# Graph attention with residual and layer norm: mask and split x turned by DMA in place of TensorE

## The chip, the cores and the metric

One core of one Trainium2 chip runs the whole kernel. The time is the device time of one execution in microseconds; the median of three executions before the change is 1922.2 us (1920.47 to 1922.7). Engines are named as the profile names them: PE (TensorE; PEld is its weight load), DVE (VectorE), ACT (ScalarE), POOL (GpSimd), SP (SyncE, which issues every DMA of this kernel on one queue).

## The reference

For each of 8 batches, with x of 2048 x 512, adj of 2048 x 2048 (int32, few ones), W of 512 x 512 and a of 1024:

```python
Wh = x @ W
e = leaky((Wh @ a1)[:, None] + (Wh @ a2)[None, :])   # leaky: slope 0.2
e = where(adj > 0, e, -9e15)
att = softmax(e, axis=0 of the two)                  # over the rows i, one column j at a time
out = layernorm(x + leaky(att @ Wh))                 # over the 512 features, eps 1e-5
```

The softmax runs over the row index i, so the kernel holds the scores with the column j on the partitions and i along the free dimension. adj arrives with i on the partitions. The mask has to be turned.

## The kernel before, in words

A tile is 128 columns j of one batch; a batch has 16 tiles. All engines walk through the same list of steps (`run`): a step l of batch b does a part of several tiles that are at different stages. `place(b, l + n)` is the tile that is n steps ahead: CAST = 8, TURN and RECT = 6, SCORE = 5, SPLIT = 4, and the main matmuls at 0. One batch is 16 steps (FIRST = 4 to LAST = 20, where steps 16 to 19 are the first four of the next batch). Every engine runs its instructions in the order in which its `step` has them, and semaphores (`wait(engine, semaphore, batch, per batch, count)`) join them.

A tile passes these stages. SP loads two 512 KB pieces of adj for the step (`adj_sb`, a ring of four). DVE casts each to a bf16 mask of 0 or -2^53 (`cast_mask`, L900). PE turns the sixteen 128 x 128 blocks of the tile's mask into the PSUM tensor `turned` (`turn_mask`, L630). ACT makes the unmasked scores (`rectify`, L476). DVE adds the turned mask to them and takes the maximum (`mask_score`, L864). ACT takes the exponential (`exponential`, L488) and rounds the result to f16 (`split_prob`, L500); DVE makes the f16 remainder (`low_prob`, L875).

Beside it the tile of x that belongs to it is projected. SP loads `x_sb`; PE turns four 128 x 128 f32 blocks of it into the PSUM bank `aux` (`turn_x`, L639); ACT scales and rounds that to f16 (`split_x`, L517), DVE makes the remainder (`low_x`, L907); PE multiplies with W in twelve matmuls (`project`, L653) into `proj`; ACT rounds the scaled result (`split_value`, L507) and DVE makes its remainder (`low_value`, L889).

Four tiles make a group (GT = 4). The main matmuls of a group (`rows`, L674 to L676) take one block of twelve matmuls for each of the 16 row tiles: 4 blocks k = 0 to 3 in each of the 4 steps of a group, into the four banks `main`. The first block of a group waits for the low parts of the group's last tile (`plo_done`, `vlo_done`), which are made in the step before. The result of a block is kept by ACT in the first group (`keep_first`, L523) or added to `acc` by DVE (`add_rows`, L920) in the others, and that frees its bank.

In steps 4 to 8 the sums for the next batch are made: three or four tiles of x per step, two sums on DVE (`sum_tile`, L780) and one on ACT (L437, whose elements go to `junk_a` and are never read). Steps 6 to 10 spread them over the partitions by small matmuls on PE (`turn_parts`, `spread_sums`, `spread_max`), through `proj` and `aux`. In steps 12 to 19 the finished batch is ended: ACT's `scale_rows` (L530), POOL's residual addition (L389), DVE's `moments` (L927) and `normalise` (L938), and SP's store.

The order within a step, before the change. PE: `project`, `turn_x`, block 0, `turn_mask`, block 1 (and `turn_parts`), blocks 2 and 3. DVE: `mask_score`, the addition of the last step's block 3, `normalise`, `low_prob`, `low_value`, the addition of block 0, the first cast, `low_x`, the reciprocal, the addition of block 1, sums, the second cast, the addition of block 2, `moments`. ACT: `split_prob`, `split_value`, `exponential`, `rectify`, `split_x`, sums, `scale_rows`, with `keep_first` among them. SP: two adj loads, `x_sb`, loads of x for sums and for the residual, the store.

Of the kernel before, what the change touches and what calls it, by code (L numbers as in the profile page):

```python
# [5 lines left out]
def graph_attention_resnorm(nc, x, adj, w, a, out):  # L6
# [23 lines left out]
    RING = 4  # L30

# [24 lines left out]
    with ctx:  # L56
# [10 lines left out]
        mask = sb("mask", [P, 2, STEPS, PAIR * P], bf16)  # L67
# [8 lines left out]
        xt_hi = sb("xt_hi", [P, 2, KT * P], f16)  # L76
        xt_lo = sb("xt_lo", [P, 2, KT * P], f16)
# [17 lines left out]
        junk_a = sb("junk_a", [P, 2, D], bf16)  # L95
# [43 lines left out]
        turned = pb("turned", [P, N], bf16)  # L139
        proj = pb("proj", [P, D])  # L140
        proj_b = proj[0:PR, 0:P // 2].bitcast(bf16)
        aux = pb("aux", [P, D])
        main = [pb(f"main{k}", [P, D]) for k in range(IT)]
# [29 lines left out]
        turn_done = sem("turn_done")  # L173
# [7 lines left out]
        xt_done = sem("xt_done")  # L181
# [84 lines left out]
        def _(sp):  # L266
# [26 lines left out]

            def step(b, l):
                if real(b, l, CAST + 1):
# [24 lines left out]
                if e is not None:  # L320
                    store(b, e)

# [102 lines left out]
        def _(act):  # L425
# [84 lines left out]
            def split_x(b, l):  # L510

                pb_, pt = place(b, l + SCORE)
                wait(act, xt_done, pb_, STEPS, pt + 1)
                wait(act, proj_done, pb_, STEPS, pt - 1)
                if pt == 0:
                    wait(act, scale_done, pb_, 1, 1)
                nc.scalar.activation(xt_hi[:, pt % 2, :], aux[:, :], ACT.Copy, scale=xscale).then_inc(xhi_done, 1)  # L517
# [15 lines left out]
            def step(b, l):  # L533
# [15 lines left out]
                if real(b, l, SPLIT):  # L549
                    split_value(b, l)  # L550

# [12 lines left out]
                if real(b, l, SCORE) and not soon:  # L564
                    split_x(b, l)
# [5 lines left out]
                rows(l, 1)  # L571
                e = ends(b, l, 0)
# [29 lines left out]
        def _(pe):  # L602
# [4 lines left out]
            def turn_parts(b, l, k):  # L607

                tb, tt = place(b, l + SPLIT)
                wait(pe, vlo_done, tb, STEPS, tt + 1)  # L610
                wait(pe, parts_made, b, (2 * BITS - 1) * GROUPS, (2 * BITS - 1) * (k + 1))
                nc.tensor.transpose(proj_b, part_of.rearrange("p i t -> p (i t)"), ident_b[:, :]).then_inc(parts_turned, 1)  # L612
# [10 lines left out]
            def turn_mask(b, l):  # L623

                pb_, pt = place(b, l + TURN)
                wait(pe, cast_done, pb_, CS * STEPS, CHUNKS * (pt // PAIR + 1))
                wait(pe, score_done, pb_, STEPS, pt)
                c = (pt % PAIR) * P
                for i in range(STEPS):
                    last = nc.tensor.transpose(turned[:, i * P:(i + 1) * P], mask[:, (pt // PAIR) % 2, i, c:c + P], ident_b[:, :])  # L630
                last.then_inc(turn_done, 1)

            def turn_x(b, l):

                pb_, pt = place(b, l + SCORE)
                wait(pe, x_in[pt % 2], pb_, 16 * STEPS // 2, 16 * (pt // 2 + 1))
                wait(pe, xlo_done, pb_, STEPS, pt)
                for k in range(KT):
                    last = nc.tensor.transpose(aux[:, k * P:(k + 1) * P], x_sb[:, pt % 2, k * P:(k + 1) * P], ident[:, :])  # L639
                last.then_inc(xt_done, 1)  # L640

            def project(b, l):

                pb_, pt = place(b, l + SPLIT)
                wait(pe, xlo_done, pb_, STEPS, pt + 1)
# [4 lines left out]
                terms = [(xt_hi, w_hi), (xt_hi, w_lo), (xt_lo, w_hi)]  # L650
                for k in range(KT):
                    for n, (l_, r_) in enumerate(terms):
                        last = nc.tensor.matmul(proj[:, :], l_[:, pt % 2, k * P:(k + 1) * P], r_[:, k, :],  # L653
# [37 lines left out]
            def step(b, l):  # L691
# [7 lines left out]
                ahead, mask_place = (2, 2) if makes and b < 0 else (0, 0)  # L699
                for k in range(ahead):  # L700
                    rows(mb, ml, k)
                if real(b, l, SPLIT):
                    project(b, l)
                pb_, pt = place(b, l + SCORE)
                if real(b, l, SCORE):
                    if spreads(b, l - 1) is not None:
                        wait(pe, spread_read, b + 1, GROUPS + 1, SPREADS[l - 1] + 1)
                    elif (pb_, pt) == (0, 0):
                        pe.wait_ge(spread_read, GROUPS + 1)
                    turn_x(b, l)  # L710
# [11 lines left out]
                if spreads(b, l) is not None:  # L722

                    pb_, pt = place(b, l + SCORE)
# [318 lines left out]
```

## Time and profile before

| | before |
|---|---|
| time, median of 3 | 1922.2 us |
| profiled execution | 1922.85 us, span 1921.0 us |
| granted TensorE clock, mean | 0.988 |
| busy PE / DVE / ACT / POOL | 97% / 82% / 61% / 16% |
| DMA moved | 271.89 MB, mean 142 GB/s |
| instructions | 28720 |

A busy share is time in which the engine has an instruction under way, over the span from the first to the last instruction. The chain of waits is followed back from the last instruction: its shares tell whose work, in that order, makes up the time. In a timeline row the first number is the start, the second the duration; consecutive instructions overlap a little, so the distance between starts is what an instruction takes from its engine. Brackets at the end of a row are idle time before it and what ended that.

### The profile page before, as it was taken

How to read it: one execution, taken by the hardware profiler on the slowest of the kernel's cores; microseconds unless marked ns; L12 is line 12 of the kernel's file. 1: busy time of each engine (PE TensorE's matmuls, PEld its weight loads, DVE VectorE, ACT ScalarE, POOL GpSimd, SP SyncE). 2: the span in 40 equal slices, each digit the busy share in tenths (PEclk: the TensorE clock that was granted, in tenths of full speed). 3: DMA queues.
4: the chain of work that ended last, by engine and by line, in shares of the span. 5: the costliest groups of instructions: out<-in, count | busy, mean ns of one | idle time of the engine just before them, and what ended most of it. 6: DMA issues, size and time to landing. Idle time of an engine off the chain costs nothing.

```text
span 1921.0 us, 28720 instructions
## 1 busy us (share of the span) xinstructions
PE 1866.7 (97%) x10326; PEld 934.4 (49%) x10326; DVE 1567.8 (82%) x2437; ACT 1174.7 (61%) x1467; POOL 300.1 (16%) x401
## 2 busy tenths in 40 slices
PE   2899999999999999999999999999999999999997
PEld 1454455545555455554455445555455544555543
DVE  8859879798797978889788897979879798787656
ACT  4876556766567646766557655576656755566522
POOL 3001013010130102201022010321003110130007
PEclk7899999999999999999999999999999999999999
DMA  6534435442454434543355443554345443453204
GB/s 213 165 128 136 127 123 185 152 157 89 151 188 148 143 110 150 178 158 124 105 176 170 139 142 110 176 179 140 109 132 177 154 145 114 138 186 126 67 0 154
DMA packets 208317, 271.89 MB, mean 142 GB/s; under 512 B 10928, under 2 KB 142000, under 8 KB 208176
## 3 DMA queue, kind: packets, MB, share of 16 engines
q1 hardware_dynamic: 208176, 270.05, 43.0%
q8 instruction: 83, 1.36, 0.3%
q14 instruction: 58, 0.48, 0.1%
HBM read 236.45 MB, written 33.55 MB: 141 GB/s over the span
## 4 chain that ended last, share of the span: by engine, by line
PE 95%; DVE 2%; issue 1%; ACT 1%; DMA 0%; POOLq 0%; SPq 0%; POOL 0%; ACTq 0%; DVEq 0%
PE main L674 23%; PE main L676 23%; PE main L675 23%; PE proj L653 17%; PE turned L630 6%; PE aux L639 3%; DVE junk_d L790 1%; PE aux L617 0%; DMA prob_lo<-in_L_gnn_W 0%; DVE acc L864 0%; PE proj L612 0%; DVE prob_lo L875 0%; ACT score L476 0%; DVE junk_d L761 0%; PE main L685 0%
## 5 line engine op out<-in xcount | busy, mean ns | idle before, releaser
L674 PE MATMUL main<-val_hi,prob_hi 128*128 128x512 f16 x2032 | 770.4, 379 | 0.0
L675 PE MATMUL main<-val_lo,prob_hi 128*128 128x512 f16 x2032 | 770.1, 379 | 0.0
L676 PE MATMUL main<-val_hi,prob_lo 128*128 128x512 f16 x2032 | 770.1, 379 | 0.0
L920 DVE TENSOR_TENSOR acc<-main,acc 128x512 f32<-128x512 f32 x384 | 262.9, 685 | 131.8 <-PE main L676 131.8
L676 PEld LDWEIGHTS main<-val_hi,prob_lo 128*128 128x128 f16 x2032 | 198.8, 98 | 239.6
L476 ACT ACTIVATE score<-si,s 128x2048 f32<-128x2048 f32 x124 | 247.3, 1994 | 103.4 <-DVE prob_lo L875 103.4
L875 DVE TENSOR_TENSOR prob_lo<-score,prob_hi 128x2048 f16<-128x2048 f32 x124 | 282.7, 2280 | 32.4 <-ACT prob_hi L500 32.4
L507 ACT ACTIVATE val_hi<-proj,inv 128x512 f16<-128x512 f32 x128 | 88.2, 689 | 352.4 <-PE proj L653 352.4
L500 ACT ACTIVATE prob_hi<-score 128x2048 f16<-128x2048 f32 x124 | 236.2, 1905 | 108.8 <-PE main L676 108.8
L674 PEld LDWEIGHTS main<-val_hi,prob_hi 128*128 128x128 f16 x2032 | 198.8, 98 | 209.6
L675 PEld LDWEIGHTS main<-val_lo,prob_hi 128*128 128x128 f16 x2032 | 198.8, 98 | 209.1
L864 DVE CUSTOM_DVE_ANT_0 score<-turned,score 128x2048 f32<-128x2048 bf16 x124 | 281.6, 2271 | 0.0
L488 ACT ACTIVATE score<-score,negm 128x2048 f32<-128x2048 f32 x124 | 248.5, 2004 | 4.1
L907 DVE SCALAR_TENSOR_TENSOR xt_lo<-aux,small,xt_hi 128x512 f16<-128x512 f32 x128 | 96.1, 751 | 158.0 <-ACT xt_hi L517 158.0
L389 POOL TENSOR_TENSOR acc<-acc,x_ring 128x512 f32<-128x512 f32 x112 | 147.5, 1340 | 358.8 <-ACT acc L530 358.8
L653 PE MATMUL proj<-w_hi,xt_hi 128*128 128x512 f16 x512 | 194.6, 380 | 0.3 <-DVE xt_lo L907 0.3
L653 PE MATMUL proj<-w_lo,xt_hi 128*128 128x512 f16 x512 | 194.3, 379 | 0.0
L653 PE MATMUL proj<-w_hi,xt_lo 128*128 128x512 f16 x512 | 194.3, 379 | 0.0
L900 DVE TENSOR_SCALAR mask<-adj_sb 128x1024 bf16<-128x1024 int32 x256 | 174.7, 684 | 0.0
L630 PEld LDWEIGHTS turned<-ident_b,mask 128*128 128x128 bf16 x2048 | 126.6, 99 | 30.8 <-issue 1.6
L780 DVE CUSTOM_DVE_ANT_0 junk_d<-x_ring,wa 128x512 bf16<-128x512 f32 x224 | 139.4, 678 | 0.0
L630 PE MATMUL turned<-ident_b,mask 128*128 128x128 bf16 x2048 | 136.8, 220 | 0.7 <-DVE peak L864 0.7
(100 smaller groups left out, 1418.3 us busy)
## 6 DMA issues: line engine op xcount, KB each, us to landing
adj_sb<-in_adj SPq DMA_DIRECT2D x256, 512.0 KB, 3.6
x_ring<-in_x SPq DMA_DIRECT2D x240, 256.0 KB, 3.9
x_sb<-in_x SPq DMA_DIRECT2D x128, 256.0 KB, 3.9
out_y<-acc SPq DMA_DIRECT2D x28, 768.0 KB, 3.6
out_y<-acc SPq DMA_DIRECT2D x22, 512.0 KB, 2.8
prob_hi<-in_x SPq DMA_DIRECT2D x4, 1024.0 KB, 11.1
prob_lo<-in_L_gnn_W SPq DMA_DIRECT2D x4, 256.0 KB, 5.5
prob_lo<-in_L_gnn_a SPq DMA_DIRECT2D x1, 512.0 KB, 4.7
```

The source lines that it names most:

```text
L476: nc.scalar.activation(score_of(b, t), si[:, :], ACT.Prelu, bias=s2[:, t:t + 1], alpha=ALPHA).then_inc(rect_done, 1)
L488: nc.scalar.activation(score_of(pb_, pt), score_of(pb_, pt), ACT.Exp, bias=negm[:, q:q + 1], accum_out=colsum[:, q:q + 1]).then_inc(exp_do ...
L500: nc.scalar.activation(prob_hi[:, pt % (2 * GT), :], score_of(pb_, pt), ACT.Copy).then_inc(phi_done, 1)
L630: last = nc.tensor.transpose(turned[:, i * P:(i + 1) * P], mask[:, (pt // PAIR) % 2, i, c:c + P], ident_b[:, :])
L653: last = nc.tensor.matmul(proj[:, :], l_[:, pt % 2, k * P:(k + 1) * P], r_[:, k, :], start=(k == 0 and n == 0), stop=(k == KT - 1 and n == 2))
L674: nc.tensor.matmul(main[k][:, :], ph, val_hi[:, first + j, :], start=(j == 0), stop=False)
L675: nc.tensor.matmul(main[k][:, :], ph, val_lo[:, first + j, :], start=False, stop=False)
L676: last = nc.tensor.matmul(main[k][:, :], pl, val_hi[:, first + j, :], start=False, stop=(j == GT - 1))
L864: nc.vector.tensor_tensor_reduce(out=score_of(pb_, pt), in0=turned[:, :], in1=score_of(pb_, pt), scale=1.0, scalar=-3.0e38, op0=ALU.add, o ...
L875: nc.vector.tensor_tensor(prob_lo[:, pt % (2 * GT), :], score_of(pb_, pt), prob_hi[:, pt % (2 * GT), :], ALU.subtract).then_inc(plo_done, 1)
L900: nc.vector.tensor_scalar(mask[:, r % 2, CR * ck:CR * ck + CR, :], adj_sb[:, k % RING, :, :], 0.0, MASKED, ALU.is_le, ALU.mult).then_inc(c ...
L920: nc.vector.tensor_tensor(acc[:, it, :], main[k][:, :], acc[:, it, :], ALU.add).then_inc(freed_vec, 1)
```

## The change

`mask` gets another layout (half of a tile pair's rows at a time, the two tiles apart), and SP turns it by `dma_start_transpose` into a new SBUF tensor `mask_t` of four slots: two transposes per step, each [128, 1024] bf16 into half of a slot. x is split before it is turned: ACT and DVE write the two f16 parts side by side into `x_parts`, and SP turns both in one transpose of [128, 1024] into `xt`. PE keeps `project`, now behind block 1, and the main blocks. `split_value` and `low_value` move behind block 1's part of their engines' step and behind the second cast; ACT's `split_x` moves right behind `exponential`. `turn_parts` goes through `aux` in place of `proj`. `turned` is gone, and ACT's `junk_a` lies in two PSUM banks.

```diff
+            def turn_mask(b, l):
+                pb_, pt = place(b, l + CAST - 1)
+                r, h = pt // PAIR, pt % PAIR
+                wait(sp, cast_done, pb_, CS * STEPS, CS * (pt + 1))
+                for j in range(PAIR):
+                    t = PAIR * r + j
+                    wait(sp, score_done, pb_, STEPS, t - MT + 1)
+                    sp.dma_start_transpose(
+                        mask_t[:, t % MT, h * IH * P:(h + 1) * IH * P].rearrange("p (i q) -> p i q", q=P),
+                        mask[:, pt % 2, j, :, :].rearrange("p i q -> p (i q)"),
+                    ).then_inc(turned_in[t % MT][h], 16)
...
             def step(b, l):
+                if real(b, l, CAST - 1):
+                    turn_mask(b, l)
                 if real(b, l, CAST + 1):
...
-                    wait(sp, xt_done, pb_, STEPS, pt - 1)
+                    wait(sp, xlo_done, pb_, STEPS, pt - 1)
...
                     store(b, e)
+                if real(b, l, SCORE):
+                    turn_x(b, l)
+            def turn_x(b, l):
+                pb_, pt = place(b, l + SCORE)
+                wait(sp, xlo_done, pb_, STEPS, pt + 1)
+                wait(sp, proj_done, pb_, STEPS, pt - 1)
+                sp.dma_start_transpose(
+                    xt[:, pt % 2, :, :].rearrange("p s (k q) -> p (s k) q", q=P),
+                    x_parts[:, pt % 2, :, :].rearrange("p s d -> p (s d)"),
+                ).then_inc(xt_in[pt % 2], 16)
...
                 if real(b, l, SCORE):
                     exponential(b, l)
+                    if not soon:
+                        split_x(b, l)
...
-                if real(b, l, SCORE) and not soon:
-                    split_x(b, l)
...
                 rows(l, 1)
+                if real(b, l, SPLIT):
+                    split_value(b, l)
...
                 for k in range(IT):
-                    if makes and k >= ahead:
+                    if makes:
                         rows(mb, ml, k)
-                    if k == mask_place and real(b, l, TURN):
-                        turn_mask(b, l)
-                    if k == 1 and spreads(b, l) in range(GROUPS):
-                        turn_parts(b, l, SPREADS[l])
+                    if k == 0 and spreads(b, l) in range(GROUPS):
+                        turn_parts(b + 1, SPREADS[l])
+                    if k == 1 and real(b, l, SPLIT):
+                        project(b, l)
...
-                wait(dve, turn_done, pb_, STEPS, pt + 1)
+                for h in range(2):
+                    wait(dve, turned_in[pt % MT][h], pb_, 16 * STEPS // MT, 16 * (pt // MT + 1))
...
-                    nc.vector.tensor_scalar(mask[:, r % 2, CR * ck:CR * ck + CR, :], adj_sb[:, k % RING, :, :],
+                    nc.vector.tensor_scalar(mask[:, pt % 2, :, CR * c:CR * c + CR, :].rearrange("p j i q -> p i j q"),
+                                            adj_sb[:, k % RING, :, :].rearrange("p i (j q) -> p i j q", q=P),
                                             0.0, MASKED, ALU.is_le, ALU.mult).then_inc(cast_done, 1)
...
                     low_prob(b, l)
-                    low_value(b, l)
...
                 cast_mask(b, l, 1)
+                if real(b, l, SPLIT):
+                    low_value(b, l)
                 rows(l, 2)
```

## Rows read from the trace of the kernel before

**Rows 1.** The page's busy times: us (share of the span) and instructions.
```profile
span 1921.0 us, 28720 instructions
...
PE 1866.7 (97%) x10326; PEld 934.4 (49%) x10326; DVE 1567.8 (82%) x2437; ACT 1174.7 (61%) x1467; POOL 300.1 (16%) x401
```

**Rows 2.** The chain of waits: shares by engine, by line, and pieces (start, us).
```profile
PE 95%; DVE 2%; issue 1%; ACT 1%; DMA 0%; POOLq 0%; SPq 0%; POOL 0%; ACTq 0%; DVEq 0%
...
by line: PE main L674 22.9%; PE main L676 22.7%; PE main L675 22.7%; PE proj L653 17.0%; PE turned L630 5.6%; PE aux L639 2.8%; issue 1.1%; DVE junk_d L790 0.8%; PE aux L617 0.5%; DMA prob_lo<-in_L_gnn_W 0.3%; DVE acc L864 0.2%; PE proj L61
...
875.20 2.70 PE proj L653 x12
890.16 2.69 PE proj L653 x12
...
1106.62 2.70 PE proj L653 x12
```

**Rows 3.** Stretches, one batch: us, then busy time (instructions) of each engine.
```profile
core 0: us, PE busy (x) PEld busy (x) DVE busy (x) ACT busy (x) POOL busy (x), PEclk, DMA share, GB/s
1200.00:1432.00 232.00, 232.00 (x1301) 116.53 (x1300) 194.53 (x302) 146.40 (x184) 35.41 (x48) 1.00 0.45 146
```

**Rows 4.** PE's timeline over one step: start, us, instruction.
```profile
745.94 0.38 PE L653 MATMUL proj<-w_hi,xt_hi 128*128 128x512 f16 x1
...
748.53 0.60 PE L639 MATMUL aux<-ident,x_sb 128*128 128x128 f32 x4
748.97 0.38 PE L674 MATMUL main<-val_hi,prob_hi 128*128 128x512 f16 x1
...
751.56 1.06 PE L630 MATMUL turned<-ident_b,mask 128*128 128x128 bf16 x16
752.45 0.38 PE L674 MATMUL main<-val_hi,prob_hi 128*128 128x512 f16 x1
...
760.22 0.38 PE L653 MATMUL proj<-w_hi,xt_hi 128*128 128x512 f16 x1
```

**Rows 5.** Costliest groups of DVE by line: count | busy us, mean ns | idle before.
```profile
L875 DVE TENSOR_TENSOR prob_lo<-score,prob_hi 128x2048 f16<-128x2048 f32 x124 | 282.7, 2280 | 32.4 <-ACT prob_hi L500 32.4
...
L864 DVE CUSTOM_DVE_ANT_0 score<-turned,score 128x2048 f32<-128x2048 bf16 x124 | 281.6, 2271 | 0.0
...
L907 DVE SCALAR_TENSOR_TENSOR xt_lo<-aux,small,xt_hi 128x512 f16<-128x512 f32 x128 | 96.1, 751 | 158.0 <-ACT xt_hi L517 158.0
...
L900 DVE TENSOR_SCALAR mask<-adj_sb 128x1024 bf16<-128x1024 int32 x256 | 174.7, 684 | 0.0
...
L780 DVE CUSTOM_DVE_ANT_0 junk_d<-x_ring,wa 128x512 bf16<-128x512 f32 x224 | 139.4, 678 | 0.0
```

**Rows 6.** DVE's timeline, a step with three sums, and the next step's first instruction.
```profile
846.41 2.28 DVE L864 CUSTOM_DVE_ANT_0 score<-turned,score 128x2048 f32<-128x2048 bf16 x1
...
854.16 0.75 DVE L907 SCALAR_TENSOR_TENSOR xt_lo<-aux,small,xt_hi 128x512 f16<-128x512 f32 x1 [0.80 <-ACT xt_hi L517]
...
855.20 0.69 DVE L920 TENSOR_TENSOR acc<-main,acc 128x512 f32<-128x512 f32 x1 [0.22 <-PE main L676]
...
860.69 2.28 DVE L864 CUSTOM_DVE_ANT_0 score<-turned,score 128x2048 f32<-128x2048 bf16 x1
```

**Rows 7.** DVE's timeline, a step with moments and normalise, in the same way.
```profile
760.58 2.26 DVE L864 CUSTOM_DVE_ANT_0 score<-turned,score 128x2048 f32<-128x2048 bf16 x1
...
771.42 0.75 DVE L907 SCALAR_TENSOR_TENSOR xt_lo<-aux,small,xt_hi 128x512 f16<-128x512 f32 x1 [0.78 <-ACT xt_hi L517]
...
776.08 2.26 DVE L864 CUSTOM_DVE_ANT_0 score<-turned,score 128x2048 f32<-128x2048 bf16 x1
```

**Rows 8.** The page's DMA queue and an issue with KB and us to landing.
```profile
q1 hardware_dynamic: 208176, 270.05, 43.0%
...
x_sb<-in_x SPq DMA_DIRECT2D x128, 256.0 KB, 3.9
```

**Rows 9.** SP's timeline: one issue and how long it held SP.
```profile
742.71 0.50 SPq L310 DMA_DIRECT2D x_sb<-in_x  x1
```

More of the change, by code:

```diff
@@ L66, in graph_attention_resnorm @@
         adj_sb = sb("adj_sb", [P, RING, CR, PAIR * P], i32)
-        mask = sb("mask", [P, 2, STEPS, PAIR * P], bf16)
+        mask = sb("mask", [P, 2, PAIR, IH, P], bf16)
+        mask_t = sb("mask_t", [P, MT, N], bf16)
         score = sb("score", [P, 2, N])
@@ L75, in graph_attention_resnorm @@
         x_ring = sb("x_ring", [P, RING, D])
-        xt_hi = sb("xt_hi", [P, 2, KT * P], f16)
-        xt_lo = sb("xt_lo", [P, 2, KT * P], f16)
+        x_parts = sb("x_parts", [P, 2, 2, D], f16)
+        xt = sb("xt", [P, 2, 2, KT * P], f16)
         w_hi = sb("w_hi", [P, KT, D], f16)
@@ L137, in upfront @@
             return b == 0 and t < GT + 2
-        turned = pb("turned", [P, N], bf16)
         proj = pb("proj", [P, D])
-        proj_b = proj[0:PR, 0:P // 2].bitcast(bf16)
         aux = pb("aux", [P, D])
+        junk_a = pb("junk_a", [P, 2, D])
+        aux_b = aux[0:PR, 0:P // 2].bitcast(bf16)
         main = [pb(f"main{k}", [P, D]) for k in range(IT)]
@@ L172, in graph_attention_resnorm @@
         cast_done = sem("cast_done")
-        turn_done = sem("turn_done")
+        turned_in = [[sem(f"turned_in{k}_{h}") for h in range(2)] for k in range(MT)]
         score_done = sem("score_done")
@@ L180, in graph_attention_resnorm @@
         inv_done = sem("inv_done")
-        xt_done = sem("xt_done")
+        xt_in = [sem(f"xt_in{k}") for k in range(2)]
         xhi_done = sem("xhi_done")
@@ L512, in split_x @@
                 pb_, pt = place(b, l + SCORE)
-                wait(act, xt_done, pb_, STEPS, pt + 1)
-                wait(act, proj_done, pb_, STEPS, pt - 1)
+                wait(act, x_in[pt % 2], pb_, 16 * STEPS // 2, 16 * (pt // 2 + 1))
+                if STEPS * pb_ + pt >= 2:
+                    wait(act, xt_in[pt % 2], pb_, 16 * STEPS // 2, 16 * (pt // 2))
                 if pt == 0:
                     wait(act, scale_done, pb_, 1, 1)
-                nc.scalar.activation(xt_hi[:, pt % 2, :], aux[:, :], ACT.Copy, scale=xscale).then_inc(xhi_done, 1)
+                nc.scalar.activation(x_parts[:, pt % 2, 0, :], x_sb[:, pt % 2, :], ACT.Copy, scale=xscale).then_inc(xhi_done, 1)
             def keep_first(b, it):
@@ L621, in spread_max @@
                 spread(aux, diag_max[:, :], 1).then_inc(spread_done, 1)
[L623 to L640, printed above, removed]
             def project(b, l):
                 pb_, pt = place(b, l + SPLIT)
-                wait(pe, xlo_done, pb_, STEPS, pt + 1)
+                wait(pe, xt_in[pt % 2], pb_, 16 * STEPS // 2, 16 * (pt // 2 + 1))
                 wait(pe, vlo_done, pb_, STEPS, pt)
@@ L649, in project @@
                     pe.wait_ge(wlo_done, 1)
-                terms = [(xt_hi, w_hi), (xt_hi, w_lo), (xt_lo, w_hi)]
+                terms = [(0, w_hi), (0, w_lo), (1, w_hi)]
                 for k in range(KT):
-                    for n, (l_, r_) in enumerate(terms):
-                        last = nc.tensor.matmul(proj[:, :], l_[:, pt % 2, k * P:(k + 1) * P], r_[:, k, :],
+                    for n, (side, r_) in enumerate(terms):
+                        last = nc.tensor.matmul(proj[:, :], xt[:, pt % 2, side, k * P:(k + 1) * P], r_[:, k, :],
                                                 start=(k == 0 and n == 0), stop=(k == KT - 1 and n == 2))
@@ L907, in low_x @@
                 nc.vector.scalar_tensor_tensor(
-                    out=xt_lo[:, pt % 2, :], in0=aux[:, :], scalar=xscale, in1=xt_hi[:, pt % 2, :],
+                    out=x_parts[:, pt % 2, 1, :], in0=x_sb[:, pt % 2, :], scalar=xscale, in1=x_parts[:, pt % 2, 0, :],
                     op0=ALU.mult, op1=ALU.subtract).then_inc(xlo_done, 1)
```

39 lines of the change are left out of this document (14 added, 25 removed).

## The prediction

> **What bounds the kernel now.** Read the busy table first [rows 1]: PE is busy for 1866.7 of 1921.0 us, DVE for 1567.8. A busy share alone proves nothing, so the chain of waits comes next [rows 2]: 95% of the span is work of PE, with only 1% of "issue"; 5.6% of it is the mask's turn on PE (`turned`, L630) and 2.8% the turn of x (`aux`, L639). So a microsecond taken from PE in the steady part is a microsecond off the end, until another engine is late. The stretches [rows 3] say how near the next one is: in the 232.00 us of one batch PE is busy throughout, DVE 194.53, ACT 146.40, and the DMA engines have 45% of their time taken. DVE has 37 us to spare per batch; it is the one to watch.
>
> **What PE loses.** One step of PE, in order of time [rows 4], goes from its first projection at 745.94 to the next at 760.22: 14.28 us. In it the four x transposes stand from 748.53 to 748.97 (0.44 us) and the sixteen mask transposes from 751.56 to 752.45 (0.89 us); the projection's twelve matmuls take from 745.94 to 748.53, 2.59 us, and a block of rows, from 748.97 to 751.56, as much. Both turns go, so a step is 14.28 - 1.33 = 12.95 us, and a step with the spreads' small matmuls (875.20 to 890.16 in [rows 2], 14.96 us) becomes 13.63. Over 128 steps that is 170 us at most. The chain has it smaller, since the first steps are not PE's: (5.6 + 2.8)% of 1921.0 = 161 us. I take 161. From the profiled execution's own 1922.85 us (span 1921.0 and 1.85 around it; 0.65 above the median of the runs, 1922.2) that leaves 1762 if nothing else becomes late.
>
> **What DVE keeps.** No DVE instruction is removed. `mask_score` reads its mask from SBUF in place of PSUM; the nearest row with two SBUF inputs of 2048 elements is L875, 2280 ns, against its own 2271 [rows 5]: nothing. `low_x` reads x from SBUF: between L780's 678 and its own 751 ns, nothing to -0.07 us. The cast writes the same 1024 elements in another order, runs of 128 still contiguous: I leave it at 684 ns; if the new order costs it its rate, the bound is twice L780's 512 elements in 678 ns, 1.36 us, or +0.67 us each and 1.35 us per step (two casts). On ACT `split_x` reads SBUF in place of PSUM and `junk_a` is written to PSUM in place of SBUF: ACT has 232.00 - 146.40 = 85.6 us idle per batch [rows 3] for these 16 + 16 instructions, so even +1 us for each of them (and no gain off the chain if they are faster) costs nothing.
>
> Now DVE's step against PE's 12.95 us. A DVE step is the distance from one `mask_score` to the next less its waits. With three sums it is 846.41 to 860.69 less 0.80 and 0.22 [rows 6], 13.26 us; with moments and normalise, 760.58 to 776.08 less 0.78 [rows 7], 14.72; what a batch's 194.53 us [rows 3] leave for its nine other steps, with one fourth tile of sums (4 to 8 are the steps with sums, 14 and 15 the two heaviest), is (194.53 - 5 x 13.26 - 2 x 14.72)/9 = 11.0. The waits on ACT's `xt_hi` (0.80, 0.78) should mostly go: `split_x` now stands right behind the exponential and no longer behind `rectify`, which itself waits for DVE's `prob_lo`. So in steps 4 to 8 of a batch DVE falls behind PE by some 0.3 us a step and by about 1.5 in step 8 (a fourth tile, two more of L780), and in steps 14 and 15 by up to 1.8 each, then catches up in lighter ones. A lag by itself costs PE little: PE's step after the one of 760.22 would begin at 774.50 [rows 4], the `mask_score` of that step at 776.08 [rows 7] starts 1.6 us later, and PE is without a gap in such a batch [rows 3].
>
> What is late next is the group boundary. `project` moves from the head of PE's step to behind the second block of rows, so `val_hi` and `val_lo` move too, `val_lo` to the last place but one of DVE's step. In every fourth step PE's next one begins with rows that need that `val_lo`. In step 15 my count is: DVE starts some 0.6 us after PE (-0.5 as step 14 begins, then 14.0 of work, two tiles to normalise in place of three, against 12.95), and has 14.72 less the moments (three of about L780's 678 ns, 2.1 with their ends) and the last addition (0.7), 11.9 us, ahead of the end of `val_lo`: 12.5 against 12.95. ACT's part is done by then (the projection ends 3 x 2.59 = 7.8 us into the step). In step 7 the margin is of the same size. So the cover holds by under half a microsecond at two of four boundaries; I put 0.5 us at each of these on average, 1 us per batch, 8 in all (0 to 35: nothing, or 2.2 us at each of 16). Start-up: the first projection waits for `xt_lo` alone now and will wait for a transfer behind it; with the 3.9 us of the nearest landing [rows 8] about 4.
>
> **What the DMA queue gains.** Per step SP issues two mask transposes and one of x, each 128x1024 elements of 2 bytes, 256 KB: 384 in all. The trace has no transpose. Low end: a plain copy's rate. 270.05 MB take 43.0% of 16 engines' 1921.0 us [rows 8], 826 us, so 256 KB take 0.80 us. High end: a transpose moves 256-byte pieces (128 elements), and each costs as much as the mean packet of now, 826 us x 16 / 208176 = 63.5 ns: 1024 pieces over 16 engines, 4.06 us. The row nearest to it in size, queue and partitions is `x_sb`, a plain load of 256 KB, so I take the low end's side, 0.8 to 1.6 us. The engines now give 826/128 = 6.45 us to a step; with three transposes 8.9 to 11.3 of 12.95: hidden. Break-even with PE is at (12.95 - 6.45)/3 = 2.17 us each.
> Latency: a mask is cast at the end of a DVE step, turned at the start of SP's next, and read one whole step (about 13 us) later at the earliest; two landings of 3.9 us fit. x has from `low_x`, 6 to 10 us into a step (SP may stand before it at a load that waits for the sums), to the projection 5.2 us into the next PE step: 8 us or more. SP's own time: issuing `x_sb` takes 0.50 us [rows 9]; by that two `adj_sb` loads, x, three ring loads and a store are 3.5 us, which leaves (12.95 - 3.5)/3 = 3.15 us per transpose before the queue itself is late. What is now queued behind the waits: behind `turn_mask`'s wait for the cast stand the next `adj_sb` loads, wanted a step and a half later; behind `turn_x`'s wait for `low_x` the next step's mask.
> The Trainium skill, "DMA: Bandwidth & Descriptors", section "Latency and other measured facts", gives 261 GB/s for a DMA transpose with a non-contiguous middle dimension; by that one takes an estimated 1.0 us. The Trainium skill, "VectorE: DVE Perf Modes", section "The three transpose paths", speaks against the change: 1309 ns for one 128x128 block by DMA. If eight blocks of a transfer came one after another it would be an estimated 10.5 us each, and the third rival below would be far worse than priced there. No row here shows either.
>
> **Sum.** 1922.85 - 161 + 8 + 4 = 1774; with the larger removal 170 and no stalls 1753. I forecast 1770 us, own range 1748 to 1810.
>
> **The rivals.**
> DVE becomes the bound: the cast loses its rate, or DVE's lag meets the boundary more often. For it: 194.53 us per batch against a new PE batch of 231.42 (875.20 to 1106.62 in [rows 2]) - 16 x 1.33 = 210; with 1.35 us per step it is 216. Against: the pieces stay contiguous, and ACT's waits go. Stalls of some 8 to 10 us per batch over 8 batches: 1840.
> SP's queue becomes the bound: SP holds for a transpose until it has landed, 3.9 us by the row of `x_sb`. For it: every transpose stands in the one in-order queue. Against: now a 256 KB load holds SP for 0.50 us, an eighth of its landing. Then 3.5 + 11.7 = 15.2 us a step, 2.25 over PE: 1770 + 288, about 2058.
> The transfers become the bound, slower than before: each transpose costs its 4.06 us on all 16 engines. Then a step takes 6.45 + 12.2 = 18.6 us, and 826 + 384 x 4.06 = 2385 us in all. For it: small pieces, and 43% already taken. Against: the mean packet of 1.3 KB surely moves more than 256 bytes in its 63.5 ns. It decides from 2.17 us per transpose, and the gain is gone at 2.17 + 152/384 = 2.57 us.
> The change doesn't deliver: PE gives its 161 us back as waits for landings that come a step late, about 1920. It needs two mask landings over 12 us; nothing in the rows comes near.
>
> **How the numbers follow.** Forecast 0.62; DVE 0.14 (1810 to 1900); transfers 0.11 (of it 0.02 between 2.17 and 2.57 us, still faster); SP 0.08; no delivery 0.05. Faster by over 0.2%, which is about what a measurement of this kernel can tell: 0.62 + 0.14 + 0.02 = 0.78; within it 0.05; slower 0.09 + 0.08 = 0.17. The range for 8 in 10 takes in the forecast and DVE's case: 1745 to 1900; SP's and the transfers' stay outside.
>
> **What would show it.** Right: PE's step at 12.95 us, PE's chain still over 90%, DVE near 92% of a batch, the DMA share near 70%, L900 at 684 ns, PE's waits at main<-val_lo short and only at group boundaries. Wrong: PE waits on the projection for `xt` (x's path too long), DVE waits at `mask_score` for `mask_t` (transfers or SP), a cast above 1 us, or an SP queue without idle time.

## The result, and the profile after

| | before | after |
|---|---|---|
| time, median | 1922.28 us (4 runs) | 1859.22 us (4 runs, 1857.76 to 1862.09) |
| ratio, 95% interval | | 0.9674 [0.9662, 0.9687] |
| PE / DVE / ACT / POOL busy | 1866.7 / 1567.8 / 1174.7 / 300.1 us | 1719.6 / 1596.0 / 1180.7 / 436.2 us |
| one batch, between the same two moments of DVE | 231.42 us | 224.25 us |

The change gains 63 us where 152 were forecast. The time lies in the range of 1745 to 1900, but the likeliest case did not happen, and 89 us of its gain have to be found.

The page of the changed kernel: busy times, the DMA queue, the chain that ended last, and two rows of the DMA issues (us to landing last).

```profile
span 1858.3 us, 23955 instructions
...
PE 1719.6 (93%) x7766; PEld 760.1 (41%) x7766; DVE 1596.0 (86%) x2437; ACT 1180.7 (64%) x1467; POOL 436.2 (23%) x401
...
q1 hardware_dynamic: 613680, 370.76, 74.4%
...
issue 33%; PE 24%; DVE 17%; POOL 15%; DMA 5%; SPq 4%; ACT 0%; DVEq 0%; POOLq 0%; ACTq 0%
...
mask_t<-mask SPq DMA_TRANSPOSE x256, 3.3
xt<-x_parts SPq DMA_TRANSPOSE x128, 3.3
```

One batch in stretches (us, then busy time and instructions of PE, PEld, DVE, ACT, POOL, then granted clock, DMA share, GB/s), and three of PE's waits (us in total, times, longest):

```profile
925.00:1150.00 225.00, 214.42 (x972) 94.78 (x970) 198.58 (x302) 146.32 (x182) 54.85 (x49) 0.98 0.76 205
```

```profile
PE main L683 <- ACT acc L553: 50.8, 20, 3.8
...
PE aux L640 <- POOL part_of L402: 12.0, 10, 2.1
PE main L683 <- DVE val_lo L886: 8.1, 7, 1.2
```

Against [rows 1], PE lost 147 us of work and its span only 63. PE's share of the chain fell from 95% [rows 2] to 24%, and POOL, at 0% before, has 15%. In a batch PE, busy throughout before [rows 3], idles 10.6 of 225.00 us, most of it (7.5 us) for `acc` of L553, which is ACT's `keep_first`. The strangest number is POOL's busy time: 300.1 to 436.2 us with the same 401 instructions, none of which the change touches. That is the thread to pull.

The costliest groups of POOL and DVE by line and shape (count | busy us, mean ns | idle before), first of the kernel before, then of the changed one; `vareps` is the addition of epsilon to three variances, and L938 and L940 are `normalise`.

```profile
L394 POOL TENSOR_SCALAR vareps<-mv 128x3 f32<-128x3 f32 x28 | 6.5, 233 | 275.8 <-DVE mv L932 275.8
...
L938 DVE TENSOR_SCALAR acc<-acc,mv,rstd 128x512 f32<-128x512 f32 x112 | 113.1, 1059 | 0.0
...
L1018 DVE TENSOR_SCALAR acc<-acc,mv,rstd 128x512 f32<-128x512 f32 x16 | 9.3, 579 | 0.8 <-POOL rstd L421 0.8
```

```profile
L861 DVE CUSTOM_DVE_ANT_0 score<-mask_t,score 128x2048 f32<-128x2048 bf16 x124 | 286.2, 2308 | 0.0
...
L423 POOL TENSOR_SCALAR vareps<-mv 128x3 f32<-128x3 f32 x28 | 61.1, 2180 | 252.0 <-DVE mv L934 252.0
...
L901 DVE TENSOR_SCALAR mask<-adj_sb 128x1024 bf16<-128x1024 int32 x256 | 173.6, 679 | 0.0
...
L940 DVE TENSOR_SCALAR acc<-acc,mv,rstd 128x512 f32<-128x512 f32 x112 | 141.4, 1312 | 30.6 <-POOL rstd L426 30.6
...
L402 POOL CAST part_of<-rest 128x4 bf16<-128x4 f32 x56 | 65.6, 1172 | 3.6
```

An instruction over three elements takes 2180 ns in place of 233. It is not the only one: POOL's casts of the spreads (L402) take 1172 ns in place of 274, and PE waits 12.0 us for them in the changed kernel, none before. `mask_score` itself takes 2308 ns against 2271 [rows 5], so it cost about what was forecast. The timelines of one step at the end of a batch show how the two go together (start, us, instruction, in brackets the idle time before and what ended it). First POOL, then DVE, then ACT, then PE of the changed kernel:

```profile
747.74 2.18 POOL L423 TENSOR_SCALAR vareps<-mv 128x3 f32<-128x3 f32 x1 [9.09 <-DVE mv L934]
750.00 0.88 POOL L426 TENSOR_TENSOR rstd<-vareps,half 128x3 f32<-128x3 f32 x1
750.85 4.09 POOL L418 TENSOR_TENSOR acc<-acc,x_ring 128x512 f32<-128x512 f32 x3
```

```profile
747.56 2.26 DVE L861 CUSTOM_DVE_ANT_0 score<-mask_t,score 128x2048 f32<-128x2048 bf16 x1
...
750.91 4.31 DVE L940 TENSOR_SCALAR acc<-acc,mv,rstd 128x512 f32<-128x512 f32 x3 [0.48 <-POOL rstd L426]
755.15 2.28 DVE L872 TENSOR_TENSOR prob_lo<-score,prob_hi 128x2048 f16<-128x2048 f32 x1
...
761.04 0.75 DVE L886 SCALAR_TENSOR_TENSOR val_lo<-proj,inv,val_hi 128x512 f16<-128x512 f32 x1 [1.69 <-ACT val_hi L536]
...
763.85 2.26 DVE L861 CUSTOM_DVE_ANT_0 score<-mask_t,score 128x2048 f32<-128x2048 bf16 x1
```

```profile
757.46 2.00 ACT L505 ACTIVATE score<-si,s 128x2048 f32<-128x2048 f32 x1 [4.65 <-DVE prob_lo L872]
759.37 1.06 ACT L553 ACTIVATE acc<-main 128x512 f32<-128x512 f32 x2
760.32 0.69 ACT L536 ACTIVATE val_hi<-proj,inv 128x512 f16<-128x512 f32 x1
```

```profile
755.85 0.38 PE L685 MATMUL main<-val_hi,prob_lo 128*128 128x512 f16 x1
760.00 0.61 PE L683 MATMUL main<-val_hi,prob_hi 128*128 128x512 f16 x1 [3.77 <-ACT acc L553]
```

`vareps` has its input and begins at 747.74, 0.18 us after `mask_score`, and ends with it, at 749.9. The same meeting took place in the kernel before (POOL, then DVE; `mask_score` there reads its mask from PSUM and runs from 776.08 to 778.3):

```profile
776.25 0.23 POOL L394 TENSOR_SCALAR vareps<-mv 128x3 f32<-128x3 f32 x1 [10.41 <-DVE mv L932]
776.56 0.88 POOL L397 TENSOR_TENSOR rstd<-vareps,half 128x3 f32<-128x3 f32 x1
777.41 3.92 POOL L389 TENSOR_TENSOR acc<-acc,x_ring 128x512 f32<-128x512 f32 x3
```

```profile
778.86 3.21 DVE L938 TENSOR_SCALAR acc<-acc,mv,rstd 128x512 f32<-128x512 f32 x3
```

So `rstd` comes 1.95 us later in POOL's step, and the residual additions behind it as well. DVE waits for `rstd` (0.48 us here), and then `normalise`, which used to begin when POOL was over a third through its additions (1.45 of 3.92 us, in the rows of before), runs beside all of them: 4.31 us for three tiles in place of 3.21. `normalise` stands ahead of `low_prob`. `low_prob` frees a score buffer for ACT's `rectify`, which waits for it 4.65 us. Behind `rectify` in ACT's order stand `keep_first` (L553), for which PE waits 3.77 us, and `split_value` (L536), for which DVE's `low_value` waits 1.69 us. So from `low_prob` to `low_value` it takes 5.89 us (755.15 to 761.04), and what delays `low_prob` delays the rest of DVE's step. The step of DVE, from one `mask_score` to the next, is 16.29 us; the forecast had at most 14.7.

The theory (S) is therefore: the mask's place in SBUF, not its turn by DMA, costs the missing gain, because POOL's instructions do not get on while a DVE instruction with two SBUF inputs runs. Two rivals came with it: D, the transposes arrive late or crowd the queue, and B, the later place of `split_value` and `low_value` in their steps runs into the group boundary.

### The profile page after: what moved, and what is told of

Its sections match the earlier page's. It is cut to its first block, busy times and chain, and to the rows that moved or that the text cites. A ratio compares the mean times of both kernels' runs of the same rounds, so it can differ in the third digit from the quotient of the medians.

```text
span 1858.3 us, 23955 instructions
## 1 busy us (share of the span) xinstructions
PE 1719.6 (93%) x7766; PEld 760.1 (41%) x7766; DVE 1596.0 (86%) x2437; ACT 1180.7 (64%) x1467; POOL 436.2 (23%) x401
## 3 DMA queue, kind: packets, MB, share of 16 engines
q1 hardware_dynamic: 613680, 370.76, 74.4%
## 4 chain that ended last, share of the span: by engine, by line
issue 33%; PE 24%; DVE 17%; POOL 15%; DMA 5%; SPq 4%; ACT 0%; DVEq 0%; POOLq 0%; ACTq 0%
POOL acc L418 8%; PE main L683 6%; PE main L685 6%; PE main L684 6%; PE proj L662 5%; POOL vareps L423 5%; DMA x_ring<-in_x 4%; DVE prob_lo L872 3%; DVE acc L922 3%; DVE junk_d L776 2%; DVE score L861 2%; SPq L304 2%; DVE x_parts L909 1%; DVE mask L901 1%; POOL part_of L402 1%
## 5 line engine op out<-in xcount | busy, mean ns | idle before, releaser
L683 PE MATMUL main<-val_hi,prob_hi 128*128 128x512 f16 x2032 | 778.9, 383 | 58.9 <-ACT acc L553 50.8
L662 PE MATMUL proj<-w_hi,xt 128*128 128x512 f16 x1024 | 326.9, 381 | 13.5 <-DMA xt<-x_parts 13.5
L683 PEld LDWEIGHTS main<-val_hi,prob_hi 128*128 128x128 f16 x2032 | 200.2, 99 | 316.8 <-ACT acc L553 60.9
L861 DVE CUSTOM_DVE_ANT_0 score<-mask_t,score 128x2048 f32<-128x2048 bf16 x124 | 286.2, 2308 | 0.0
L418 POOL TENSOR_TENSOR acc<-acc,x_ring 128x512 f32<-128x512 f32 x112 | 150.9, 1373 | 326.5 <-ACT acc L560 326.5
L886 DVE SCALAR_TENSOR_TENSOR val_lo<-proj,inv,val_hi 128x512 f16<-128x512 f32 x128 | 95.5, 746 | 116.9 <-ACT val_hi L536 116.9
L662 PE MATMUL proj<-w_lo,xt 128*128 128x512 f16 x512 | 194.8, 380 | 0.0
L423 POOL TENSOR_SCALAR vareps<-mv 128x3 f32<-128x3 f32 (+1 forms) x42 | 91.7, 2184 | 411.1 <-DVE mv L934 411.1
L940 DVE TENSOR_SCALAR acc<-acc,mv,rstd 128x512 f32<-128x512 f32 x112 | 141.4, 1312 | 30.6 <-POOL rstd L426 30.6
L513 ACT ACTIVATE negm<-peak 128x1 f32<-128x1 f32 x128 | 25.7, 201 | 222.4 <-DVE peak L861 222.0
L662 PEld LDWEIGHTS proj<-w_hi,xt 128*128 128x128 f16 x1024 | 100.5, 98 | 135.8 <-DMA xt<-x_parts 14.3
L402 POOL CAST part_of<-s 128x4 bf16<-128x4 f32 x28 | 25.7, 916 | 528.0 <-DVE s_next L776 528.0
```

The source lines that it names most:

```text
L418: nc.gpsimd.tensor_tensor(acc[:, t, :], acc[:, t, :], x_ring[:, t % RING, :], ALU.add).then_inc(resid_done, 1)
L662: last = nc.tensor.matmul(proj[:, :], xt[:, pt % 2, side, k * P:(k + 1) * P], r_[:, k, :], start=(k == 0 and n == 0), stop=(k == KT - 1 an ...
L683: nc.tensor.matmul(main[k][:, :], ph, val_hi[:, first + j, :], start=(j == 0), stop=False)
L861: nc.vector.tensor_tensor_reduce(out=score_of(pb_, pt), in0=mask_t[:, pt % MT, :], in1=score_of(pb_, pt), scale=1.0, scalar=-3.0e38, op0=A ...
```

## The experiments

All times are medians of four runs, with the kernel before timed on the same chip beside them (1922.4 us beside e1, e3, e4 and e5, 1923.47 beside the others).

**e1, the change with the mask operand in PSUM.** `mask_score` reads zeros from a PSUM bank; everything else, the transposes among them, stays. The mask is left out of the result. To make room `junk_a` has one bank.

```diff
-                    out=score_of(pb_, pt), in0=mask_t[:, pt % MT, :], in1=score_of(pb_, pt), scale=1.0, scalar=-3.0e38,
+                    out=score_of(pb_, pt).rearrange("p (r c) -> p r c", r=2),
+                    in0=flat.rearrange("p (r c) -> p r c", r=1).to_broadcast([P, 2, N // 2]),
+                    in1=score_of(pb_, pt).rearrange("p (r c) -> p r c", r=2), scale=1.0, scalar=-3.0e38,
```

> The changed kernel, but mask_score adds a PSUM bank of zeros (read twice over) in place of mask_t from SBUF; every transpose, wait and order stays. The mask is left out of the result, and ACT's unread sums' elements have one PSUM bank in place of two. Theory S (the new SBUF operand: a DVE instruction with two SBUF inputs keeps POOL's instructions out, so the row variance's epsilon add on POOL takes 2.2 us in place of 0.23, the residual additions come 2 us later and collide with normalise): that add is back at 0.2 us, normalise back near 1.06 us, DVE's steps of 16.3 us at the end of a batch fall to 14 to 15, a batch takes 210 to 214 us, the whole 1765 to 1795. Theory D (the three DMA transposes per step are what is late): nothing changes, 1855 to 1865. Theory B (the later place of val_hi and val_lo before the group boundary): nothing changes, 1855 to 1865.

Measured: 1779.22 us, ratio 0.926 [0.9244, 0.9275]. Its groups by line and the waits of PE (us in total, times, longest):

```profile
L866 DVE CUSTOM_DVE_ANT_0 score<-flat,score 128x2048 f32<-128x2048 bf16 x124 | 281.9, 2273 | 0.2 <-issue 0.2
...
L426 POOL TENSOR_SCALAR vareps<-mv 128x3 f32<-128x3 f32 x28 | 6.5, 233 | 260.7 <-DVE mv L941 260.7
...
L947 DVE TENSOR_SCALAR acc<-acc,mv,rstd 128x512 f32<-128x512 f32 x112 | 112.6, 1055 | 0.0
```

```profile
PE proj L665 <- DMA xt<-x_parts: 13.1, 2, 11.6
...
PE main L686 <- ACT acc L556: 10.6, 15, 1.2
```

The operand's place alone is worth 80.0 of the 89 missing us. `vareps` is back at 233 ns, `normalise` at 1055, and PE's wait for `keep_first` falls from 50.8 us (20 times, up to 3.8) to 10.6. All 384 transposes are still made, and its q1 has 78.2% of the engines' span, more than the changed kernel's 74.4%; so of the missing 89 D and B have at most the other 9 us between them. PE's wait for `val_lo` at the group boundary, 8.1 us at L683 in the changed kernel, does not occur in e1 (L686 there). The wait of `low_value` for `val_hi` stays: 1.69 us in the same step, and again 5.90 us from `low_prob` to `low_value` (727.68 to 733.58). So a late `low_prob` reaches the end of DVE's step undiminished.

**e3, the kernel before with the mask operand in SBUF.** Everything of before stays, PE's turn of the mask too (its result is not read); `mask_score` reads zeros from SBUF, so the mask is left out of the result.

```diff
+        flat = sb("flat", [P, N], bf16)
...
-in0=turned[:, :], in1=score_of(pb_, pt)
+in0=flat[:, :], in1=score_of(pb_, pt)
```

> The kernel before, but mask_score adds an SBUF tensor of zeros in place of the PSUM tensor that PE turns the mask into; PE still turns it, and nothing is transposed by DMA. The mask is left out of the result. Theory S: the epsilon add on POOL goes from 0.23 to about 2.2 us, normalise from 1.06 to about 1.3, DVE's steps at the end of a batch from 14.5 to 15.5 us to about 16.3; PE's own step of 14.28 hides part of it: 1935 to 1970 in all. Theories D and B: no transpose and no new order here, so 1920 to 1926.

Measured: 1978.54 us, ratio 1.0292 [1.0277, 1.0308]: 56 us slower than before, a little beyond the expectation of S. The two groups by line, and PE's wait:

```profile
L396 POOL TENSOR_SCALAR vareps<-mv 128x3 f32<-128x3 f32 x28 | 61.0, 2179 | 266.6 <-DVE mv L936 266.6
...
L942 DVE TENSOR_SCALAR acc<-acc,mv,rstd 128x512 f32<-128x512 f32 x112 | 141.4, 1312 | 30.4 <-POOL rstd L399 30.4
```

```profile
PE proj L655 <- DVE xt_lo L911: 41.5, 29, 2.6
```

Without one DMA transpose and in the old order, the same two durations appear (2179 and 1312 ns). With e1 this settles the cause: put in or taken out by itself, the operand moves the time by 56 and 80 us.

**e4, the kernel before without PE's turns.** One transposed block of mask and one of x are left (for the semaphores); the other 18 of 20 per step are left out, and most of mask and x with them, so this prices the removal alone.

```diff
-                for i in range(STEPS):
+                for i in range(1):
...
-                for k in range(KT):
+                for k in range(1):
...
```

> The kernel before with one of sixteen mask blocks and one of four x blocks turned on PE, no DMA transposes, old order; most of mask and x are left out of the result. It prices what the removal of PE's turns is worth by itself: 1922.85 less 161 to 170 with 2 of 20 blocks kept, so PE's step is near 13.1 us and the time 1765 to 1790 if nothing else is late. Theory S: as said, and within 20 us of e1. Theories D and B: as said too, but e1 stays near 1859, so some 80 us apart from it.

Measured: 1835.48 us, ratio 0.9549 [0.9535, 0.9563]. The 1765 to 1790 expected were wrong: taking PE's turns away gives 87 us, not 152. What holds it is DVE's wait in the old order:

```profile
DVE xt_lo L912 <- ACT xt_hi L518: 162.8, 124, 3.8
```

That is the wait of [rows 5], 158.0 us there, where PE's longer step covered it. The prediction said that it "should mostly go" because `split_x` moves; it did not say that the forecast hangs on it. For the second set of runs that made a theory O, that the new order is worth its share by `split_x`'s move, against P, that it is the later place of the projection and of `split_value`. So:

**e10, e4 with `split_x` right behind `exponential`**, as the change has it.

```diff
                 if real(b, l, SCORE):
                     exponential(b, l)
+                    if not soon:
+                        split_x(b, l)
...
-                if real(b, l, SCORE) and not soon:
-                    split_x(b, l)
```

> e4_no_turns (the kernel before with one of sixteen mask blocks and one of four x blocks turned on PE; most of mask and x are left out of the result), and on top of it ACT's split_x right behind the exponential, as in the change. e4 came out at 1835, 56 us above e1, with DVE's low_x idle for 163 us in all until ACT's split_x was done. Theory O (this one move of split_x is what the change's new order is worth): low_x's idle time falls below 20 us, a batch comes down to about 211 us, 1775 to 1800. Theory P (the place of the projection and of val_hi and val_lo is what it is worth): 1825 to 1836, nothing changes.

Measured: 1782.42 us, ratio 0.9269 [0.9254, 0.9285]; PE's share of the chain is 95% again. The wait, as it stands in the line's row:

```profile
L912 DVE SCALAR_TENSOR_TENSOR xt_lo<-aux,small,xt_hi 128x512 f16<-128x512 f32 x128 | 94.9, 742 | 8.7 <-ACT xt_hi L518 8.7
```

So the order of one ACT instruction is worth 53 us of the gain once PE is shorter. And e10, which has no DMA transpose at all, lies within 4 us of e1, which has all 384. The two blocks that stay on PE cost e10 an estimated 20 us (its plain PE step is 13.11 us, e1's 12.95, over 128 steps). Without them e10 would be near 1762, so the transposes and the rest of the new order together cost e1 about 17 us by this estimate. Some 8 of these are the later first projection (62.5 us in place of 54.8).

**e5, the residual additions on DVE.** If POOL's additions are what stretches `normalise`, take them away from POOL, in all batches but the last.

```diff
-                        nc.gpsimd.tensor_tensor(acc[:, t, :], acc[:, t, :], x_ring[:, t % RING, :], ALU.add).then_inc(resid_done, 1)
...
+                for t in ENDS[e]:
+                    wait(dve, hleaky_done, b, STEPS, t + 1)
+                    wait(dve, xres_in[t % RING], b, 16 * STEPS // RING, 16 * (t // RING + 1))
+                    nc.vector.tensor_tensor(acc[:, t, :], acc[:, t, :], x_ring[:, t % RING, :], ALU.add).then_inc(resid_done, 1)
                 for k, t in enumerate(ENDS[e]):
                     wait(dve, resid_done, b, STEPS, t + 1)
```

> The changed kernel, but for all batches except the last the residual additions (three of 512 elements per step) run on DVE ahead of the moments, in place of POOL. Theory S: DVE gains 112 instructions of about 0.68 us but normalise no longer meets POOL's additions, 1.31 to about 0.55 us each, and POOL's short chain stays (epsilon add still 2.2 us): a step at the end of a batch goes from 16.3 to about 15.2 us, the whole to 1805 to 1840. Theories D and B: DVE has 77 us more to do and the same lateness, 1860 to 1900.

Measured: 1837.29 us, ratio 0.9555 [0.954, 0.9569]. Groups by line, and PE's longest new wait:

```profile
L938 DVE TENSOR_SCALAR acc<-acc,mv,rstd 128x512 f32<-128x512 f32 x112 | 54.9, 544 | 30.4 <-POOL rstd L420 30.4
...
L923 DVE TENSOR_TENSOR acc<-acc,x_ring 128x512 f32<-128x512 f32 x112 | 70.8, 684 | 0.0
...
L417 POOL TENSOR_SCALAR vareps<-mv 128x3 f32<-128x3 f32 x28 | 61.0, 2180 | 336.3 <-DVE mv L932 336.3
```

```profile
PE proj L656 <- DMA xt<-x_parts: 51.7, 26, 12.0
```

`normalise` alone takes 544 ns, where it has 1312 beside POOL's additions. Its saving pays for the additions on DVE: 54.9 + 70.8 = 125.7 us against 141.4. The wait for `rstd` stays at 30.4 us, since `vareps` still stands behind `mask_score`. And a new wait comes up: the ring buffers of the residual come free later (DVE adds at the end of its step), SP's load stands waiting for them (239.0 us, 55 times, up to 11.7), and the transpose of x is queued behind that load. The prediction named a load of this kind ahead of `turn_x` in a bracket; it begins to matter only when the additions end later (here, and in e7, where POOL's additions are slower: 28.4 us of waiting for `xt`, against 13.5 in the changed kernel).

**e7, the change with `normalise` behind `low_prob`**, and nothing else. The contention stays; what moves is who stands behind it.

```diff
-                e = ends(b, l, 2)
-                if e is not None:
-                    normalise(b, e)
                 if real(b, l, SPLIT):
                     low_prob(b, l)
+                e = ends(b, l, 2)
+                if e is not None:
+                    normalise(b, e)
```

> The changed kernel with DVE's normalise behind low_prob in place of ahead of it; POOL's work stays. Theory S: normalise no longer waits for rstd, but POOL's additions now meet low_prob (two SBUF inputs as well), which shuts them out or waits for them, so the collision moves and the time stays within 15 us of 1859: 1845 to 1875. If it is only normalise's early place that costs: 1800 to 1830.

Measured: 1806.98 us, ratio 0.9395 [0.9381, 0.9409]. S had expected 1845 to 1875 and missed; the other expectation, that only the early place of `normalise` costs, held. Its groups by line:

```profile
L418 POOL TENSOR_TENSOR acc<-acc,x_ring 128x512 f32<-128x512 f32 x112 | 186.7, 1691 | 326.7 <-ACT acc L560 326.7
...
L940 DVE TENSOR_SCALAR acc<-acc,mv,rstd 128x512 f32<-128x512 f32 x112 | 141.8, 1316 | 15.1 <-POOL rstd L426 15.1
...
L426 POOL TENSOR_TENSOR rstd<-vareps,half 128x3 f32<-128x3 f32 x28 | 51.2, 1828 | 2.3
```

The contention is not less but more: `normalise` as slow as before, POOL's additions 1691 ns in place of 1373, and `rstd` 1828 in place of 881, since it now meets `low_prob`, DVE's other instruction with two SBUF inputs of 2048 elements. Yet PE's wait for `keep_first` is gone, and the time is 52 us shorter. I had weighed the lost DVE time too high. What cost PE most is that a late `normalise` stood ahead of `low_prob`, and so ahead of everything that ACT does behind `rectify`. Not all of the 52 us need be of the 80: with `low_prob` earlier, `low_value` no longer waits for `val_hi` in these steps, a wait that e1 has too. Two steps of DVE at the end of a batch take 13.95 and 14.20 us, where e1 has 14.63 and 14.35. The same move with the operand in PSUM was not run.

**e6, e5 and e7 together.** The edit is the sum of the two; in short:

```diff
-                        nc.gpsimd.tensor_tensor(acc[:, t, :], acc[:, t, :], x_ring[:, t % RING, :], ALU.add).then_inc(resid_done, 1)
+                    nc.vector.tensor_tensor(acc[:, t, :], acc[:, t, :], x_ring[:, t % RING, :], ALU.add).then_inc(resid_done, 1)
...
-                    normalise(b, e)
                 if real(b, l, SPLIT):
                     low_prob(b, l)
...
+                    normalise(b, e)
```

> e5 (residual additions on DVE) with normalise behind low_prob. Theory S: the 30 us in which normalise waits for rstd go, about 0.5 to 1.1 us in each of 42 steps, and low_prob, hence ACT's rectify and keep_first, come 1.4 us earlier: 1837 falls to 1800 to 1825. Theory D (what is left in e5 is the transfers): 1830 to 1840.

Measured: 1795.97 us, ratio 0.934 [0.9326, 0.9354]. The two edits gain 22 and 52 us apart and 63 together, a little more than S expected. What is left is mostly SP's: PE still waits 36.5 us for `xt`, against 13.1 in e1.

**e8, e6 with `moments` and SP's `turn_x` earlier.** In steps 16 and above, whose main blocks are those of the next batch's first group and are kept by ACT, `moments` (with the additions) stands ahead of `low_value`; SP issues the transpose of x ahead of the residual's loads and the store.

```diff
+                e = ends(b, l, 1)
+                if e is not None and l >= STEPS:
+                    moments(b, e)
                 if real(b, l, SPLIT):
                     low_value(b, l)
...
+                if real(b, l, SCORE):
+                    turn_x(b, l)
                 e = ends(b, l, 0)
                 if e is not None:
                     for t in ENDS[e]:
                         load_resid(b, t)
...
-                if real(b, l, SCORE):
-                    turn_x(b, l)
```

> e6, and in a batch's last steps (those without row additions) DVE does the residual additions and the moments ahead of low_value, where it now waits 1.7 to 2.3 us for ACT's val_hi; and SP turns x ahead of the residual loads, for which it waited while PE waited for xt (52 us in e5). Theory S: the steps at the end of a batch come to 13 to 14 us, a batch to 211 to 215, 1785 to 1810, better than both kernels. Theory D: 1825 to 1840.

Measured: 1772.2 us (1771.45 to 1776.16), ratio 0.922 [0.9206, 0.9233], the whole computation with the mask in SBUF, and 13 us under the expectation. Its busy times and groups by line:

```profile
PE 1694.8 (96%) x7766; PEld 758.0 (43%) x7766; DVE 1560.6 (88%) x2549; ACT 1177.3 (67%) x1467; POOL 245.2 (14%) x289
```

```profile
L417 POOL TENSOR_SCALAR vareps<-mv 128x3 f32<-128x3 f32 x28 | 33.8, 1207 | 300.6 <-DVE mv L932 300.6
...
L938 DVE TENSOR_SCALAR acc<-acc,mv,rstd 128x512 f32<-128x512 f32 x112 | 54.7, 541 | 0.0
```

`vareps` meets `mask_score` in part of its executions only (1207 ns in the mean), nothing waits for `rstd`, and PE is busy 96% of the span. This version is 87 us faster than the change and 150 faster than before. It is also 7 us faster than e1, so the moves are worth something apart from the contention. How much of the last 24 us is `moments` and how much SP's order was not separated.

## Why the prediction missed

**The step that failed** is the one on `mask_score`: "`mask_score` reads its mask from SBUF in place of PSUM; the nearest row with two SBUF inputs of 2048 elements is L875, 2280 ns, against its own 2271 [rows 5]: nothing". The instruction's own duration was right (2308). What was left out is what it does to another engine. It was priced from DVE's rows alone, while POOL's short instructions stand in the same microseconds: `moments` ends a step, `mask_score` begins the next, and `vareps` begins with it. The price is 80 us (e1), and not one term of the sum or rival held it. The row nearest to it was in the trace: `normalise` takes 1059 ns beside POOL's additions and 579 ns in the tail (L938 and L1018 above), one form with two durations, a sign that DVE and POOL get in each other's way.

The Trainium skill, "SBUF — State Buffer", section "Who interferes with whom", says that a DVE instruction with two SBUF inputs contends with a GpSimd instruction that reads SBUF, and one with at most one SBUF input, outside the 2-port modes, does not. By that rule the step was not free; the traces agree, `vareps` being 2180 ns with the mask in SBUF and 233 with it in PSUM, in both kernels.

**PE's saving** was right: its busy time fell by 147 us, and by 168 against e1, where no 21 us are added by a lower clock (below); 170 was the forecast's most. PE's plain step is 12.95 us in e1 and in the changed kernel, as forecast, and e1 reaches a batch of 212.26 us against 210. That "PE's chain" would stay over 90% failed with the step above; in e10 it is 95%.

**DVE's heavy steps**: 14.72 us were forecast with moments and normalise, and e1 has 14.63 where the changed kernel has 16.29. But the forecast counted two such steps with lighter ones behind them, and e1 has five in a row of 14.01 to 14.63; the last two have less work and wait 1.69 us for `val_hi`. The share of a batch that DVE is busy, about 92% forecast, is 88% (198.58 of 225.00 us, from 925 to 1150), because the batch is longer. DVE's busy time grew by 28.2 us. `normalise` alone grew by 28.3 (141.4 - 113.1), `low_prob` by 7.6 and `mask_score` by 4.6, and the others together fell by 12.

**The group boundary** was put at 1 us per batch, 8 in all; PE's wait for `val_lo` at main is 8.1 us (7 times). That the two agree is luck: e1 has no such wait, so it belongs to the steps that the contention lengthens and not to the margin that was counted. The larger wait at main has another cause, `keep_first` behind `rectify`.

**`split_x` and `low_x`**: the wait for `xt_hi` went from 158.0 to 4.8 us as said. That the forecast stands on it (53 us, e4 against e10) was not said. And another wait for ACT came in its place, for which the forecast had nothing:

```profile
DVE val_lo L886 <- ACT val_hi L536: 116.9, 76, 3.7
```

It was 11.7 us before, it is 119.4 in e1, and it is 12.6 in e10, which keeps the old place of `split_value` and `low_value`. So it belongs to the new order of the projection and these two, with the contention or without; what it costs by itself was not measured.

**The transposes.** The share of the DMA engines was forecast near 70% and is 74.4%. With the other transfers at 826 us as before, (0.744 x 1858.3 - 826)/384 = 1.45 us each, an estimate, inside 0.8 to 1.6. They land after 3.3 us, against 3.9 assumed, and hold SP for 1.24 us (x) to 1.33 (mask), against 3.15 from which the queue would be late. The casts keep their rate, 679 ns. So SP's queue and the transfers fell as rivals. The Trainium skill's 261 GB/s ("DMA: Bandwidth & Descriptors", section "Latency and other measured facts") gave an estimated 1.0 us; the 1.45 us here decide. The Trainium skill, "VectorE: DVE Perf Modes", section "The three transpose paths", has 1309 ns for one block; that eight come one after another, an estimated 10.5 us, is excluded by the landing of 3.3.

**Start-up**: 4 us forecast; the first projection begins at 62.7 us in place of 55.5, 7 us later.

**The rival nearest in time** was "DVE becomes the bound", 1840 us. Its place was right, the last steps of a batch, and its reasons were not: no cast lost its rate, and without the contention PE has no wait for `val_lo` there. In e1, where only the operand is back in PSUM, that rival would have kept its loss.

Of the 9 us between e1 and the forecast, 3 are start-up; PE also has 10.6 us of short waits for `keep_first` there, and none of the 8 us forecast at the boundary. I did not split them further; how much of them comes from the wait for `val_hi` stays open.

## What to carry to other kernels

When an operand moves from PSUM to SBUF, price it on the engine that shares the path as well: list what GpSimd runs during that DVE instruction, and who waits for it. Look in the trace for one form of instruction with two durations, and for an untouched engine whose busy time grows with the same count: a blocked instruction shows as a long one, not as a wait. Where a contention can't be removed, move the late instruction behind those that other engines wait for in order; here that took off 52 us with the contention still there. And ask where a wait goes when its instruction is moved: 153 us of waiting left one instruction, and 105 came to another.

## What the runs showed of the hardware

DVE's `tensor_tensor_reduce` over 2048 elements with both inputs in SBUF held POOL's three-element addition for its whole length: 2180 ns in place of 233. With one of the inputs in PSUM the same instruction took as long (2273 against 2308 ns), and POOL was free. It goes the other way too: `normalise` takes 541 to 544 ns a tile alone and 1312 beside POOL's additions.

A wait of PE can cost more than its length. The stretches around the wait shown above (us, then busy time of PE, PEld, DVE, ACT and POOL, granted clock, DMA share, GB/s):

```profile
756.00:760.00 4.00, 0.23 (x2) 0.00 (x1) 3.35 (x5) 2.54 (x3) 0.00 (x0) 0.95 0.54 200
760.00:763.00 3.00, 3.00 (x8) 1.07 (x9) 1.96 (x4) 3.00 (x6) 0.00 (x0) 0.50 1.00 192
763.00:766.00 3.00, 3.00 (x15) 1.36 (x14) 2.96 (x5) 2.61 (x3) 1.98 (x1) 1.00 0.98 259
```

After nearly 4 us without work the granted clock of the next stretch is 0.50, the lower of its two levels (1.2 GHz): 8 matmuls in the time of 15. PE's busy time is 1719.6 us in the changed kernel and 1698.5 in e1 with the same 7766 matmuls, so about 21 us of PE's time are paid there; how many of the 80 us these make, no run separates.
